# A two-layer transformer on 8 cores: order of the first attention's context and projection, and place of the weight loads

### What is the reference?

```
x  = L0_attn_x                                   # (4, 1024, 256)
xn = layernorm(x)
# first layer: attention over the head axis (16 x 16 scores a token), soft decision tree of depth 8
qkv     = (xn @ W_qkv + b_qkv) -> (B, S, 16, 48)
scores  = einsum('bshd,bsgd->bshg', q, k) / 4
context = einsum('bshg,bsgd->bshd', softmax(scores), v)
ffn     = leaf_probs(sigmoid((xn @ Wq.T) @ routers.T)) @ leaf_values @ Wout_w.T + Wout_b
x = x + context @ W_out + b_out + ffn
xn = layernorm(x)
# second layer: causal attention; 8 experts with top 2, and a shared expert
x = x + causal_attn(xn) + moe(xn)
```

### What does the change do?

It reorders the list of events of a step. The load of the context (`cload0`) moves from the end of a step to the start of the next one; the scaling of the context (`ctx0`) moves from early in the step to behind the product with v; its projection (`out0`), the addition and the statistics (`add0`, `stats1`) move from the end of a step to the middle of the next, and `norm1`, `turn1` and `low1` of that tile follow them. The transposed maxima (`negT0`), the tree (`tree0`) and the stacking loads (`stack0`) stand earlier in the step. The four stores of the context are issued by SyncE instead of ScalarE. The loads of W_out, W_kqv, W_o and the router's weights (1.3 MB) move from behind the second pair of tiles to the preamble of SyncE's queue.

```diff
@@ def slot(i):
     of("vload0", i)
     of("max0", i, True)
-    of("norm1", i - 3)
+    of("cload0", i - 2)
+    if i + 1 >= TB - CH:
+        of("stack0", i + 1)
     of("neg0", i)
+    order += [("norm0", 0, j) for j in tiles] * even
     of("exp0", i - 1, True)
-    order += [("norm0", 0, j) for j in tiles] * even
-    of("ctx0", i - 2)
+    if CH <= i < TB - 2 * CH:
+        of("stack0", i + CH)
+    of("out0", i - 3)
     of("leafT0", i - 1)
     of("llow0", i - 1)
+    of("add0", i - 3)
+    of("stats1", i - 3)
     order += [("qk0", 0, u) for u in sides] * odd
-    of("clow0", i - 2)
-    if i + 1 >= TB - CH:
-        of("stack0", i + 1)
+    of("negT0", i)
     of("vg0", i + 1)
-    of("turn1", i - 3)
+    of("tree0", i + 1)
+    of("norm1", i - 3)
     order += [("turn0", 0, j) for j in tiles] * even
     of("pv0", i - 1)
-    if CH <= i < TB - 2 * CH:
-        of("stack0", i + CH)
+    of("turn1", i - 3)
     order += [("split0", 0, u) for u in sides] * odd + [("low0", 0, j) for j in tiles] * even
+    of("ctx0", i - 2)
     of("low1", i - 3)
-    of("out0", i - 2)
-    of("add0", i - 2)
-    of("negT0", i)
-    of("stats1", i - 2)
-    of("tree0", i + 1)
-    of("cload0", i - 1)
+    of("clow0", i - 2)
     return order
@@ def orders():
-    alone += [("vg0", 0, 0), ("tree0", 0, 0), ("stats0", 0, 1)] + [("stack0", 0, j) for j in second] + [("wload0", 0, 0)]
+    alone += [("vg0", 0, 0), ("tree0", 0, 0), ("stats0", 0, 1)] + [("stack0", 0, j) for j in second] 
...
-    cut = rest.index(("low1", 0, OWN - 1)) + 7
+    cut = rest.index(("low1", 0, OWN - 1)) + 2
@@ SyncE
             sp.dma_start(xs[:, OWN:TB, :], xv[:, OWN:TB, :]).then_inc(s["others_loaded"], 16)
+            for dst, src in ((wout_s, w_out), (w1_s, w_kqv), (wo_s, w_o), (rw_s[:, :, :], router_w)):
+                sp.dma_start(dst, wv(src)).then_inc(s["w_loaded"], 16)
...
+                elif kind == "pv0":
+                    sp.wait_ge(s["c0_evac"], n + 1)
+                    for c in range(Q4):
+                        sp.dma_start(scr_c0[n, c].rearrange("q d h t -> (q d) (h t)"),
+                                      CA0[32 * c:32 * c + (KD + 1) * DK // KD, :, :].rearrange("p h t -> p (h t)")).then_inc(c0_stored[n % 2], 16)
...
-                elif kind == "wload0":
-                    for dst, src in ((wout_s, w_out), (w1_s, w_kqv), (wo_s, w_o), (rw_s[:, :, :], router_w)):
-                        sp.dma_start(dst, wv(src)).then_inc(s["w_loaded"], 16)
@@ ScalarE, kind == "pv0"
-                    act.wait_ge(s["c0_evac"], n + 1)
-                    for c in range(Q4):
-                        act.dma_start(scr_c0[n, c].rearrange("q d h t -> (q d) (h t)"),
-                                      CA0[32 * c:32 * c + (KD + 1) * DK // KD, :, :].rearrange("p h t -> p (h t)")).then_inc(c0_stored[n % 2], 16)
```

### What does the profiler show before the change?

One profiled execution on the slowest core, in us unless ns is written; L12 is line 12 of the kernel. 1 busy time (PEld: TensorE's weight loads), 2 busy tenths in 40 slices (PEclk: granted clock), 3 DMA queues, 4 the chain that ended last, 5 costly groups with the idle time before them and its releaser, 6 DMA issues.

```text
span 375.5 us, 6134 instructions; the slowest of 8 cores (366.4 to 375.5 us)
## 1 busy us (share of the span) xinstructions
PE 302.3 (81%) x2228; PEld 229.7 (61%) x2228; DVE 224.0 (60%) x466; ACT 171.8 (46%) x322; POOL 130.6 (35%) x223
## 2 busy tenths in 40 slices
PE   1557596338966496999999999999988989898994
PEld 0556595328966495878887888966664444443353
DVE  3457447316746755185478679669775767775023
ACT  3333254405744353044555357434234657576660
POOL 7010766004474756536356743334450000000000
PEclk9958588857988987599999999999999999999898
DMA  8658979986673959205154325992005800000001
GB/s 133 124 100 174 171 129 246 251 175 122 125 108 66 202 108 198 50 4 160 23 148 119 113 85 155 176 269 91 0 0 106 166 2 3 0 2 0 2 2 56
DMA packets 64767, 39.08 MB, mean 104 GB/s; under 512 B 41653, under 2 KB 59706, under 8 KB 64354
## 3 DMA queue, kind: packets, MB, share of 16 engines
q1 hardware_dynamic: 61186, 31.84, 39.2%
q0 software_dynamic: 1248, 3.18, 4.5%
q10 hardware_dynamic: 2304, 3.67, 3.7%
HBM read 29.32 MB, written 9.22 MB: 103 GB/s over the span
## 4 chain that ended last, share of the span: by engine, by line
PE 57%; DMA 10%; DVE 10%; SPq 9%; issue 6%; ACT 5%; ACTq 1%
PE PS L1132 31%; PE PS L1331 5%; DMA scr_qk<-piece 5%; PE PS L1294 4%; PE PS L1318 4%; SPq L562 3%; DMA piece<-scr_c 3%; DVE nmp L915 3%; SPq L532 3%; PE PS L1209 2%; DMA piece<-in_w_qkv 2%; DVE piece L743 2%; PE PS L1190 1%; ACTq L1028 1%; PE PS L1218 1%
## 5 line engine op out<-in xcount | busy, mean ns | idle before, releaser
L1132 PE MATMUL PS<-xb,piece 128*128 128x512 f32 (+1 forms) x336 | 81.6, 392 | 2.9 <-DVE xb L743 2.9
L915 DVE TENSOR_REDUCE nmp<-PS 128x1 f32<-128x512 f32 (+1 forms) x96 | 53.5, 597 | 26.1 <-PE PS L1297 23.8
L1132 PEld LDWEIGHTS PS<-xb,piece 128*128 128x128 f32 x336 | 60.1, 210 | 13.3 <-DVE xb L743 3.7
L1112 ACT ACTIVATE piece<-PS 128x1024 f32<-128x1024 f32 (+3 forms) x64 | 42.3, 705 | 19.3 <-PE PS L1321 10.9
L1132 PE MATMUL PS<-piece,piece 128*128 128x512 f32 (+1 forms) x216 | 48.6, 374 | 0.0
L1132 PEld LDWEIGHTS PS<-piece,piece 128*128 128x128 f32 x216 | 38.1, 216 | 4.8
L730 POOL TENSOR_TENSOR piece<-piece,piece 128x512 fp32r<-128x512 f32 x20 | 28.8, 1440 | 30.5 <-ACT piece L1078 30.5
L1294 PE MATMUL PS<-piece,piece 103*128 103x512 bf16 (+1 forms) x96 | 31.0, 348 | 1.8 <-DVE nmp L915 1.5
L743 DVE TENSOR_TENSOR piece<-piece,piece 128x128 fp32r<-128x128 f32 (+3 forms) x26 | 23.4, 927 | 13.6 <-ACT piece L1051 7.7
L1318 PE MATMUL PS<-piece,piece 103*128 103x512 bf16 (+3 forms) x128 | 29.6, 307 | 1.6 <-ACT piece L1084 0.9
L726 POOL TENSOR_TENSOR piece<-piece,piece 128x512 f32<-128x512 f32 x16 | 21.0, 1314 | 25.5 <-DVE piece L890 25.5
(11 more groups left out here) (152 smaller groups left out, 557.7 us busy)
## 6 DMA issues: line engine op xcount, KB each, us to landing
scr_qk<-piece SPq DMA_DIRECT2D x8, 384.0 KB, 9.4
piece<-scr_qk SPq DMA_DIRECT2D x16, 192.0 KB, 4.6
piece<-in_w_gate SPq DMA_DIRECT2D x10, 256.0 KB, 3.2
piece<-in_w_up SPq DMA_DIRECT2D x10, 256.0 KB, 3.3
piece<-in_w_down SPq DMA_DIRECT2D x10, 256.0 KB, 4.6
piece<-scr_qk SPq DMA_DIRECT2D x16, 128.0 KB, 4.6
piece<-scr_v POOLq DMA_DIRECT2D x8, 256.0 KB, 3.4
piece<-scr_cmb ACTq DMA_DIRECT2D x8, 256.0 KB, 3.7
```

The source lines that it names most:

```text
L915: V.tensor_reduce(nmp[:, hh, i, part:part + 1], PS[:, BANK[event], 0:a_width(i, part)], AX.X, ALU.max).then_inc(s["a_maxed"], 1)
L1112: A.activation(PT[n % 2][:, 2 * p:2 * p + 2, 0:w], PS[:, 2 * p:2 * p + 2, 0:w], ACT.Exp, scale=SCALE).then_inc(s["p_ready"], 1)
L1132: last = M.matmul(to, left(a, k), right(z, k), start=start and n == 0, stop=stop and n + 1 == len(passes))
```

### How fast was the old version?

| | |
|---|---|
| median of 3 runs | 375.21 us (375.15 to 377.12) |
| profiled execution, its own time | 377.27 us |
| span of its slowest core (core 6) | 375.5 us |
| spans of the 8 cores | 366.4 to 375.5 us |
| TensorE busy | 302.3 us, 81% |
| VectorE, ScalarE, GpSimd busy | 224.0, 171.8, 130.6 us |
| moved by DMA | 39.08 MB |
| granted TensorE clock, mean of core 6 | 0.900 |

### What did the forecast say?

The prediction took the first layer as bound by waits, chiefly TensorE's for the context's round trip. It summed 375.2 - 9.5 (waits gained) + 2 (later start) = 367.7 us, forecasting 368 us with a range from 359 to 378.

### What happened to the run time?

The kernel now needs 0.77% more time.

| | before | changed |
|---|---|---|
| median of 20 runs each | 375.15 us (371.38 to 377.39) | 378.78 us (374.03 to 383.15) |
| ratio to before, 95% interval | | 1.0077 (1.0047 to 1.0107) |
| profiled execution, its own time | 377.27 us | 382.96 us |
| spans of the cores | 366.4 to 375.5 us | 368.2 to 381.2 us |
| DMA moved | 39.08 MB | 39.09 MB |

The change makes the kernel 0.8% slower; 368 us had been forecast. In some executions some cores have a lower granted clock than the others and the time is longer; the ratios leave such runs out, and in the changed kernel's profile this is so for cores 4 and 5, so the others are read.

The account below looks back on a forecast made before the run.

Parts of the forecast that it names:

- What holds TensorE is the context's round trip; 9 to 10 us of 19.0 are gained.: First layer: projections wait for the context's store and transposed load; moving them half a step later gains 9 to 10 us.
- the four waits: TensorE's waits at rows beginning a projection or gate product, 19.0 us in all (11.6 and 7.4), expected gone.
- the longest wait: Longest of TensorE's projection or gate waits, taken as 4.9 us, under the 5 us or more added to the allowance.
- the maxima's chain: First layer: with those waits gone, TensorE next meets this chain over VectorE and the next tiles' loads.
- The weights ahead of the first store make the start 7 us later; 5 us come back, so it costs 2 us.: Kernel start: 1.3 MB ahead of the first split's store; 7 us later, 5 us back, 2 us net.
- SyncE takes over four issues a step; it costs nothing.: Each step: the context's stores leave ScalarE freer and cost nothing where SyncE has slack.
- The change acts on the first 150 us; the attention behind them keeps its work.: Scope: only the first 150 us change, where TensorE idles 15.1 of 50 us between 100 and 150 us.
- Otherwise 380 us, since the start is not recovered and the evacuation's waits delay the stacking loads.: Rival: start's 7 us stay, stacking loads 2 us later in some steps, deferral brings 4 us; slower by over 0.5%: 0.20.

### Why was the prediction wrong?

Forecast were 368 us (359 to 378), faster with a chance of 0.68. Measured were 378.8 us, 0.8% slower.

**The main cause.** The change shortens the first layer, but lengthens the stage behind it, in which the layer's last tiles, the second layer's keys and the experts share a TensorE that has hardly any idle time (3.3 of 115.6 us on core 7): on the mean core from 115.6 to 122.9 us, first to last expert gate. With the projection a step later, one more tile's projection falls out of the last step with idle time into that stage, and the last tile is ready later, so that the keys' round trip through DRAM and the last expert's weights, which start behind it, make TensorE wait. On core 7, where the stage grew by 8.0 us, TensorE worked 2.0 us more and idled 6.0 us more (6.1 us in the 43 us from the 13th gate to the 18th and 2.2 in the 25 us ahead of them, against 2.3 and none before). With the old order put back from step 6 on, so that the stage's list of events is that of before, and all else of the change kept, the stage took 115.6 us again and the kernel 370.6 and 371.8 us, a ratio of 0.9845 (0.9761 to 0.9928). With the old order back from step 7 only, so that tile 4's projection stayed in the stage, it took 122.3 us and nothing was won. And with the kernel before given the new order from step 7 on, without tile 4's projection in the stage, it took 124.7 us and the kernel was 2.4% slower (TensorE waited there for the second layernorm, 5.5 us in three waits, and not as in the changed kernel). So either half, the moved events or the new order within the stage, is enough to lengthen it by about as much as both, and both had to go. The 1.5% rest on two runs; the length of the stage was the same on all eight cores.

**"What holds TensorE is the context's round trip; 9 to 10 us of 19.0 are gained."** Right for three of the four waits, and near in size: from 6.2 us behind at the first maxima the changed kernel is 5.0 ahead at the first gate, an 11.2 us swing, and with the weights put back where they were, so that the start is not late, the lead went from 0.3 us at the first maxima to 8.1 at the first gate. The fourth wait, the first tile's, stayed, with 10.4 us instead of 7.4; the prediction took 4.9 us for the longest wait and passed it over. It is one for SyncE's queue: the load that was moved to the next step stands there behind 4.2 us of issues of an expert's weights, which it had stood ahead of. As the prediction said, the maxima's chain took the place of the others, with a part that it did not see: GpSimd holds up VectorE there.

**"The weights ahead of the first store make the start 7 us later; 5 us come back, so it costs 2 us."** The direction was right, the sizes too large: with them put back the first maxima came at 39.8 instead of 44.5 us, so 4.7 us (1.3 MB at 171 GB/s are 7.6, which the prediction put at 7), and tile 3's at 84.2 instead of 85.3. The net was 0 and not 2: by the first gate the two stood at 148.2 and 148.0 us.

**"SyncE takes over four issues a step; it costs nothing."** Not refuted for the merged stage: in the kernel with the old order from step 6 on it was no shorter with ScalarE issuing them again (116.6 against 115.6 us, the difference on two cores at a lower granted clock). Whether they change the front is open.

**"The change acts on the first 150 us; the attention behind them keeps its work."** This step failed. The attention did keep its time, but the stage between 150 and 270 us did not: it holds the last four steps of the reordered pipeline, and what is moved a step later at the end of a pipeline is moved out of it into what follows. The prediction put this stage's change at nothing; it was 7.3 us. Had the lead at the first gate lasted, 5.0 us, the time would have been 370 us, and the kernel with the old order from step 6 on took 370.6 and 371.8 us.

**"Otherwise 380 us, since the start is not recovered and the evacuation's waits delay the stacking loads."** The size was near, the mechanism wrong: the start was recovered.

### What carries over to other kernels?

A stage later in a software pipeline is paid for at its end: ask which events the extra step pushes past the last stretch with idle time, and what waits for the last tile. Where the pipeline drains into a stage that keeps an engine full, go deeper only in the steps ahead of it and return to the short order before the drain; here that turned 0.8% slower into 1.5% faster (in two runs). Measure a lead at several marks, not only at the end: it told here where 5 us had been won and where 7 were lost. And when a load moves in a list, look at what its queue now issues ahead of it.

### What did the runs show of the hardware?

A tiny operation of VectorE can take as long as a big one of GpSimd. The timeline of the changed kernel, core 6, VectorE and then GpSimd:

```profile
103.06 0.39 DVE L771 SCALAR_TENSOR_TENSOR nr<-nm,ns 128x16 f32<-128x16 f32 x1
103.48 3.35 DVE L772 CAST ns<-nr 128x16 bf16<-128x16 f32 x1
106.87 0.19 DVE L773 TENSOR_TENSOR ns<-nr,ns 128x16 bf16<-128x16 f32 x1
```

```profile
103.38 3.41 POOL L718 TENSOR_TENSOR piece<-piece,piece 128x1536 fp32r<-128x1536 f32 x1
```

The kernel before did the same cast in 0.18 us:

```profile
107.35 0.18 DVE L768 CAST ns<-nr 128x16 bf16<-128x16 f32 x1
```

In the changed kernel one operation of this chain takes 3.2 to 3.4 us in two or three steps on every core (mostly this cast, on core 6 twice the subtraction behind it, L773), always while GpSimd splits an expert's weights, and TensorE waits for the chain's end (10.3 us in four waits on core 6). In the kernel before GpSimd's operation fell on another one of VectorE, on core 6 the scaling of a context (3.56 us at 126.29, otherwise 0.43). The Trainium skill, SBUF — State Buffer, "Who interferes with whom", says that the two engines share a port pair, and that whichever issues first an instruction that needs the pair holds it for the whole instruction. The trace agrees: VectorE's cast ends when GpSimd's operation does, 0.04 us apart. What the kernel would gain without it was not tried.

TensorE's clock fell in the merged stage of the changed kernel, on most cores. In windows of 10 us from 240 us on, core 1 of the changed kernel:

```profile
240.00:250.00 10.00, 8.73 (x50) 6.40 (x49) 6.06 (x10) 3.22 (x5) 1.54 (x2) 1.00 1.01 234
250.00:260.00 10.00, 7.70 (x40) 5.08 (x39) 8.31 (x15) 4.32 (x6) 5.12 (x4) 0.98 0.60 125
260.00:270.00 10.00, 9.41 (x37) 5.61 (x35) 6.56 (x10) 1.68 (x3) 1.88 (x2) 0.68 0.00 0
```

After two windows with 1.3 and 2.3 us of idle time the granted clock was 0.68 of full speed on the mean of the third, so part of it ran at the lower of the two levels, 1.2 GHz. On core 1 of the kernel before, which idled 0.4 and 0.6 us in the first two of these windows, it stayed at 1.00 in all three. Idle time of this size does not bring it down every time: of the six cores read of the changed kernel five had a window between 250 and 270 us with 0.66 to 0.90 as the lowest, but core 7 idled 2.3, 2.2 and 1.6 us in the three windows and stayed at 1.00. In the kernel before and in the one with the old order from step 6 on no core fell there. As the stage grew by 8.0 us on core 7 too, the clock is not the main cause of that.
